# The end part of a two-layer kernel: attention outputs read in place, heads by token halves, and the rank products moved around the routing

**Profile.** How to read it: one execution, slowest core, us unless ns; L and a number is a source line. 1 busy time by engine, 2 the same in 40 slices (tenths; PEclk the granted TensorE clock), 3 DMA queues, 4 the chain that set the end, 5 groups by cost and what they waited for, 6 DMA issues and landing times.

```text
span 1504.5 us, 30988 instructions
## 1 busy us (share of the span) xinstructions
PE 1418.8 (94%) x8757; PEld 1201.9 (80%) x8757; DVE 948.3 (63%) x2727; ACT 898.1 (60%) x2714; POOL 576.2 (38%) x680
## 2 busy tenths in 40 slices
PE   4989998889999989799999999999999998999997
PEld 4855556777777767699999999999999997888865
DVE  6435326777777783388888888888888873333333
ACT  3011125777777773488888888888888884222221
POOL 2100001333233336777767776777777730000000
PEclk9997999999999999899999999999999999999999
DMA  6701653544445436778888888888888883355101
GB/s 175 281 11 57 212 178 128 168 155 154 139 139 168 140 112 203 258 255 285 287 286 289 289 292 284 287 286 281 289 282 286 280 266 113 113 166 178 45 1 56
DMA packets 233320, 296.13 MB, mean 197 GB/s; under 512 B 29146, under 2 KB 170010, under 8 KB 233266
## 3 DMA queue, kind: packets, MB, share of 16 engines
q1 hardware_dynamic: 202066, 190.72, 38.6%
q0 software_dynamic: 31200, 104.73, 21.0%
HBM read 232.39 MB, written 61.95 MB: 196 GB/s over the span
## 4 chain that ended last, share of the span: by engine, by line
PE 74%; ACT 11%; DVE 9%; issue 3%; DMA 1%; SPq 1%; ACTq 0%; DVEq 0%
PE PS L619 63%; PE PS L616 11%; ACT x1T L1155 4%; ACT x1T L1180 4%; DVE stat L1375 3%; ACT M_ L1072 2%; DVE R_ L1372 1%; DVE x1T L1372 1%; ACT R_ L1072 1%; DVE A_ L1372 1%; ACT A_ L1072 1%; DVE A_ L1369 1%; DMA scratch_vn<-M_ 1%; DVE A_ L1654 1%; SPq L300 1%
## 5 line engine op out<-in xcount | busy, mean ns | idle before, releaser
L619 PE MATMUL PS<-R_ 128*128 128x512 f32 (+3 forms) x2952 | 721.3, 389 | 27.1 <-DVE R_ L1372 20.1
L619 PEld LDWEIGHTS PS<-R_ 128*128 128x128 f32 (+2 forms) x2952 | 530.9, 195 | 129.7 <-issue 18.5
L1072 ACT ACTIVATE M_<-PS 128x512 f32<-128x512 f32 (+2 forms) x490 | 270.8, 554 | 177.9 <-PE PS L616 102.1
L616 PE MATMUL PS<-cst,M_ 128*128 128x128 f32 x1632 | 253.1, 278 | 29.8 <-DVE A_ L1654 21.4
L616 PEld LDWEIGHTS PS<-cst,M_ 128*128 128x128 f32 x1632 | 200.6, 143 | 69.3 <-issue 34.2
L549 POOL TENSOR_TENSOR x1T<-x1T 128x512 f32<-128x512 f32 x80 | 102.8, 1285 | 383.7 <-DVE x1T L1372 383.7
L571 POOL DMA_INDIRECT A_<-scratch_kT,idc x212 | 207.4, 978 | 61.5 <-issue 53.3
L619 PE MATMUL PS<-M_ 128*128 128x128 f32 (+1 forms) x1408 | 227.1, 305 | 0.4 <-ACT M_ L1072 0.4
L1372 DVE TENSOR_TENSOR R_<-A_,R_ 128x288 fp32r<-128x288 f32 (+2 forms) x312 | 172.0, 552 | 78.4 <-ACT R_ L1072 78.1
L1694 DVE CUSTOM_DVE_ANT_0 M_<-PS,M_ 128x544 f32<-128x544 f32 x256 | 184.3, 720 | 37.6 <-issue 30.3
L1072 ACT ACTIVATE R_<-A_ 128x288 fp32r<-128x288 f32 (+2 forms) x312 | 157.9, 512 | 76.6 <-PE PS L619 61.7
(11 more groups left out here) (106 smaller groups left out, 1123.7 us busy)
## 6 DMA issues: line engine op xcount, KB each, us to landing
A_<-scratch_kT SPq DMA_DIRECT2D x300, 128.0 KB
scratch_qT<-M_ SPq DMA_DIRECT2D x32, 512.0 KB, 3.0
M_<-scratch_qT SPq DMA_DIRECT2D x32, 512.0 KB
scratch_oT<-M_ SPq DMA_DIRECT2D x30, 512.0 KB
A_<-scratch_oT SPq DMA_DIRECT2D x8, 1920.0 KB, 10.6
A_<-scratch_kpad POOLq DMA_DIRECT2D x4, 2048.0 KB, 12.9
M_<-in_L_cond_k_cache SPq DMA_DIRECT2D x8, 1024.0 KB, 6.8
scratch_kT<-A_ SPq DMA_DIRECT2D x8, 1024.0 KB, 5.0
```

Source lines behind the costliest of these rows:

```text
L616: return nc.tensor.transpose(o, i, cst[0:rows, C_ID:C_ID + rows])
L619: return nc.tensor.matmul(o, l, r, start=start, stop=stop)
L1072: return nc.scalar.activation(o, i, ACT.Copy)
```

**Timings so far.**

| what | us |
|---|---|
| time, median of 3 executions | 1507.1 (1505.33 to 1508.32) |
| the profiled execution: its time | 1506.36 |
| the profiled execution: its span | 1504.5 |
| PE busy in the span | 1418.8 (94%) |
| DVE busy | 948.3 (63%) |
| ACT busy | 898.1 (60%) |
| GpSimd (POOL) busy | 576.2 (38%) |

**Computes.**

```python
# L1 attention: 32 batches x 32 tokens (1024 tokens), 32 query heads of 128, hidden 512
o = jnp.einsum('bhqk,bkhd->bqhd', probs, v_all)
o = o.reshape(bsz, seqlen, HQ * D)
h = jnp.einsum('bse,de->bsd', o, Wo)                      # 4096 -> 512
# L1 experts: 8 experts of rank 64, the two best by the gate
gate_probs = softmax(h @ gate_w.T)
weights, sel = top_k(gate_probs, 2); weights /= weights.sum(-1)
out = sum_e w_full[:, e] * (h @ lora_A[e].T @ lora_B[e].T)
x = x + out
```

**Change tried.**

- The last two batches' outputs are no longer copied by DMA from `M_` into `A_` beside the other 30; ACT and DVE split them straight from `M_` in operations of their own (`round_end`, `split_end`, semaphore `he_ok`), for every head.
- The eight banks of low-rank transposes go to all eight PSUM banks in the order 0, 2, 4, 6, 1, 3, 5, 7, instead of twice through banks 0 to 3. Head 0 is split ahead of them, and its products start bank by bank (first token half, then second).
- The last head goes by token halves too and signals every bank; ACT and DVE split each bank of the result when it is done; the gate waits bank by bank.
- The rank product 5 moves behind the transposes of the expert weights, 6 behind the first two spreads and 7 behind the next two; the spreads 4 to 7 stand around the first output block, and the order of ACT's and DVE's work follows.

The diff, without the declarations of semaphores:

```diff
@@ -264,15 +264,17 @@
         GU = 4
 
         A_OG, M_HD, M_LA, M_LB = 0, 16 * KB, 40 * KB, 88 * KB
-        M_AH, M_AL = 16 * KB, (32 * KB, 36 * KB, 64 * KB, 68 * KB)
+        M_AH, M_AL = (28 * KB, 32 * KB, 36 * KB, 56 * KB), (60 * KB, 64 * KB, 68 * KB, 84 * KB)
         M_RW, M_SP, A_H, A_ZF, A_LG = 112 * KB, 72 * KB, 0, 16 * KB, 24 * KB
 
         def group_weights(par, hh=None):
             t, o = ((M_, 64 * KB), (A_, 40 * KB))[par]
             return v(t, o, [HID, 4], [1, HID]) if hh is None else wide(t, o + hh * 512)
 
+        LORA_BANK = (0, 2, 4, 6, 1, 3, 5, 7)
+
         def hidden_split(n):
-            return (M_LA + (n - 4) * 1024) if n >= 4 else (56 * KB + n * 1024) if n < 2 else (104 * KB + (n - 2) * 1024)
+            return (M_LA + (n - 4) * 1024) if n >= 4 else (16 * KB + n * 1024) if n < 2 else (104 * KB + (n - 2) * 1024)
 
         block = ctx.enter_context(nc.Block())
 
@@ -456,11 +458,6 @@
                 sp.dma_start(v(A_, A_OG + par * 4096, [128, B - 2], [1, 128]),
                              dap(oT, g * 128, [[HQ * S, P], [P * HQ * S, B - 2], [1, 128]])).then_inc(hg_in[par], 16)
 
-            def heads_end(g, par):
-
-                sp.dma_start(v(A_, A_OG + par * 4096 + 128 * (B - 2), [128, 2], [1, 128]),
-                             v(M_, M_OT + g * 128, [HQ * S, 2], [1, 128])).then_inc(he_in[par], 16)
-
             sp.wait_ge(wo_out, 128)
             heads_weights(0, 0)
             for par in range(2):
@@ -471,15 +468,11 @@
             heads_weights(1, 1)
             sp.wait_ge(s_done, B * HK)
             heads(1, 1)
-            sp.wait_ge(o_cp, B * 2)
-            heads_end(0, 0)
-            heads_end(1, 1)
             with sp.Fori(1, HQ // 8) as i:
                 for par in range(2):
-                    sp.wait_ge(hl_ok, i * 8 + (4 * par - 4))
+                    sp.wait_ge(he_ok, i * 8 + (4 * par - 4))
                     heads_weights(i * 2 + par, par)
                     heads(i * 2 + par, par)
-                    heads_end(i * 2 + par, par)
             sp.wait_ge(tp_done, 136)
             sp.dma_start(v(x1T, 0, [HID, NT], [1, HID]), dap(x1d, 0, [[HID, P], [P * HID, NT], [1, HID]])).then_inc(x1_back, 16)
 
@@ -961,36 +954,46 @@
 
             pe.wait_ge(slot_in[0], 432)
             pe.wait_ge(slot_in[1], 496)
-            for n in range(2):
-                for j in range(4):
-                    if n:
-                        pe.wait_ge(lal_ok, j + 1)
-                    for k in range(4):
-                        last = tp(bank(j, P, k * P), raw(n, k, j, t=x1T))
-                    last.then_inc(tp_done, 1)
-
-
-            pe.wait_ge(o_cp, B * 2)
-            pe.wait_ge(lal_ok, 8)
-
-            def project_head(m, r, start, stop):
+            for k in range(8):
+                if k == 2:
+                    pe.wait_ge(pt_cp, B * HK)
+                    pe.wait_ge(o_cp, B * 2 - 1)
+                if k == 6:
+                    pe.wait_ge(ptt_cp, B * 2)
+                    pe.wait_ge(o_cp, B * 2)
+                for q in range(4):
+                    last = tp(bank(LORA_BANK[k], P, q * P), raw(k // 4, q, k % 4, t=x1T))
+                last.then_inc(tp_done, 1)
+
+
+            def project_head(m, r, start=False, halves=False, stop=False):
                 pe.wait_ge(hl_ok, m + 1)
+                if not halves:
+                    pe.wait_ge(he_ok, m + 1)
                 wh, wl, oh, ol = (M_HD + r * 3072 + a for a in (0, 512, 1024, 2048))
-                for j in range(NJ):
-                    for half in range(2):
-                        o = bank(j * 2 + half)
-                        mm(o, rounded(wh + j * P, P), rounded(oh + half * 512), start, False)
-                        mm(o, rounded(wl + j * P, P), rounded(oh + half * 512), False, False)
-                        last = mm(o, rounded(wh + j * P, P), rounded(ol + half * 512), False, stop)
-                last.then_inc(hd_done, 1)
-
-            project_head(0, 0, True, False)
-            project_head(1, 1, False, False)
+                order = [(j, half) for half in range(2) for j in range(NJ)] if halves else [(j, half) for j in range(NJ) for half in range(2)]
+                for n, (j, half) in enumerate(order):
+                    if start:
+                        if n == NJ:
+                            pe.wait_ge(he_ok, m + 1)
+                        pe.wait_ge(lal_ok, n + 1)
+                    o = bank(j * 2 + half)
+                    mm(o, rounded(wh + j * P, P), rounded(oh + half * 512), start, False)
+                    mm(o, rounded(wl + j * P, P), rounded(oh + half * 512), False, False)
+                    last = mm(o, rounded(wh + j * P, P), rounded(ol + half * 512), False, stop)
+                    if stop:
+                        last.then_inc(hd_done, 1)
+                if not stop:
+                    last.then_inc(hd_done, 1)
+
+            project_head(0, 1, start=True, halves=True)
+            project_head(1, 0)
             with pe.Fori(1, HQ // 2 - 1) as i:
                 for r in range(2):
-                    project_head(i * 2 + r, r, False, False)
-            project_head(HQ - 2, 0, False, False)
-            project_head(HQ - 1, 1, False, True)
+                    project_head(i * 2 + r, 1 - r)
+            project_head(HQ - 2, 1)
+            pe.wait_ge(he_ok, HQ)
+            project_head(HQ - 1, 0, halves=True, stop=True)
 
 
             def three(o, ah, al, bh, bl, start, stop):
@@ -999,14 +1002,14 @@
                 return mm(o, al, bh, False, stop)
 
             def hidden_in(half, j):
-                return rounded(M_AH + j * TOK + half * 512), rounded(M_AL[j] + half * 512)
+                return rounded(M_AH[j] + half * 512), rounded(M_AL[j] + half * 512)
 
             def gate(half):
 
-                pe.wait_ge(al_ok, half * 4 + 4)
                 if half == 0:
                     pe.wait_ge(rwl_ok, 1)
                 for j in range(NJ):
+                    pe.wait_ge(al_ok, half * 4 + j + 1)
                     last = three(bank(2 * half, rows=E1), rounded(M_RW + j * E1, E1), rounded(M_RW + (NJ + j) * E1, E1),
                                  *hidden_in(half, j), j == 0, j == NJ - 1)
                 last.then_inc(lgf_done, 1)
@@ -1049,21 +1052,24 @@
             for t in range(NT):
                 last = tp(bank(1, E1, t * E1), v(A_, A_LG + t * P, [1, P], rows=E1), E1)
             last.then_inc(lg_done, 1)
-            for n in range(3, 6):
-                ranks(n)
+            ranks(3)
+            ranks(4)
             weights_to_experts(1, E1)
-            ranks(6)
+            ranks(5)
             pe.wait_ge(ct_cp, 2)
             spread(0)
             spread(1)
-            ranks(7)
+            ranks(6)
             spread(2)
             spread(3)
-            for t in range(NT):
+            ranks(7)
+            spread(4)
+            spread(5)
+            tokens_out(0)
+            spread(6)
+            spread(7)
+            for t in range(1, NT):
                 tokens_out(t)
-                if t < 2:
-                    spread(4 + 2 * t)
-                    spread(5 + 2 * t)
 
 
         @block.scalar
@@ -1286,40 +1292,56 @@
             with act.Fori(1, B // 2 - 1) as i:
                 two_batches(i)
             two_batches(B // 2 - 1)
-            turned_tails(B // 2 - 1, 3)
-            output(B // 2 - 1, 3)
-
-
-            for n in range(2):
-                for j in range(4):
-                    act.wait_ge(tp_done, (32 + n) * 4 + j + 1)
-                    copy(rounded((M_LA, M_LB)[n] + j * 512), bank(j)).then_inc(lah_ok, 1)
-            copy(v(R_, M_RW - 16 * KB, [E1, NJ], [1, E1]), v(small, P + E0, [152, NJ], [1, E1])).then_inc(rw_ok, 1)
-
-
-            def round_head(g, par, hh, first=False):
-                m, r = g * 4 + hh, hh % 2
+
+
+            def round_weights(g, par, hh, first=False):
+                m, r = g * 4 + hh, (hh + 1) % 2
                 if hh == 0:
                     act.wait_ge(hg_in[par], (g - par) * 16 + 32)
                 if not first:
                     act.wait_ge(hd_done, m - 1)
-                o = M_HD + r * 3072
-                copy(rounded(o), group_weights(par, hh)).then_inc(hh_ok, 1)
-                if hh == 0:
-                    act.wait_ge(he_in[par], (g - par) * 8 + 16)
-                copy(rounded_blocks(o + 1024, B), v(A_, A_OG + par * 4096 + hh * S, [128, B], [1, S])).then_inc(hh_ok, 1)
-
-            for par in range(2):
-                for hh in range(4):
-                    round_head(par, par, hh, par == 0 and hh < 2)
+                copy(rounded(M_HD + r * 3072), group_weights(par, hh)).then_inc(hh_ok, 1)
+
+            def round_outputs(par, hh):
+                copy(rounded_blocks(M_HD + (hh + 1) % 2 * 3072 + 1024, B - 2),
+                     v(A_, A_OG + par * 4096 + hh * S, [128, B - 2], [1, S])).then_inc(hh_ok, 1)
+
+            def round_end(g, par, hh):
+
```

(104 more changed lines are left out.)

**After the run.** Run time went down by 1.3%.

| kernel | median us | range | executions |
|---|---|---|---|
| before, beside it | 1506.21 | 1504.72 to 1508.32 | 4 |
| changed | 1487.06 | 1485.68 to 1489.12 | 4 |

The ratio is 0.987 with a 95% interval of 0.9856 to 0.9883: the changed kernel is 19.15 us faster.

A forecast was written before the change was run, and what follows sets the result against it. TensorE was taken to bound the part that changes; savings of 4.5 + 1.8 + 5.6 + 7 us were summed to 19 to 20 us, giving 1487 us, with 1483 to 1493 holding 8 times in 10.

The forecast's parts named there:

- Ahead of the first head: Before head 0's products: splitting head 0 ahead of the low-rank transposes saves 4.5 us of waiting and 1.8 us of slow clock.
- Behind the last head: After the last head: splitting under its second half removes 3.3 us of waiting and some 2.3 us of slow clock.
- Behind the gate: From 1460 us to the last matmul: moved rank products fill waits, 8 us back less about 1 us.
- a new wait: In the part with the moved rank products: TensorE waits about 1 us for the split of the routing weights.
- The heads' own rate stays: In the 32 heads: rate unchanged, as the extra small ScalarE and VectorE operations fit under 24 matmuls.
- the way to a slower kernel that was named: In the heads: added operations fall behind TensorE, 1 us a head, 32 us in all, about 1519 us; slower 0.03.
- The sum of 19 to 20 us: Whole change: the savings 4.5 + 1.8 + 5.6 + 7 us, all on the path.

**Why the prediction was right.**

The cause of the 19.15 us (1506.21 to 1487.06, ratio 0.987 with 0.9856 to 0.9883) is that TensorE, the engine that sets the time of this part, stood still 12.1 us in the end part and now 0.2, and that its matmuls there, part of which ran at a slow clock behind such stops, now all run at a granted clock of 1.00, which gives 7.1 us more; the last 0.9 us are mostly short waits between the transposes ahead of the first head. All are read from one profile of each kernel, from the start of the last eight attention products to the last addition to the output: 255.45 us before, 235.44 after.

- **Ahead of the first head: 4.5 us of waiting and 1.8 us of slow clock were predicted.** The way to head 0 went from 9.17 to 4.41 us, 4.76 less. With head 0's split put back behind the low-rank banks, and TensorE waiting for all eight of them, the way was 9.15 us again, and the heads, at the slow clock at first, took 1.6 us longer: 6.3 us in all. Right in mechanism and nearly in size: the row that the 1.8 us were read from counts 23 matmuls in 7.10 us, but its weight loads are 24, so the slow clock there cost 1.7. Reading the last outputs in place is not the gain: alone in the kernel before it gave 1507.28 against 1508.02 us, with an interval of the ratio (0.9979 to 1.0004) that holds 1.
- **Behind the last head: 3.3 us of waiting and 2.3 us of slow clock were predicted.** The stretch from the first head to the routing's transposes fell by 7.60 us, of which 3.27 are the stop and 4.33 slow matmuls at both ends of the stretch; with the 1.6 to 1.8 us of the first head taken off, 5.8 to 6.0 remain here. Right for the two profiled executions. The step is weaker than it sounded: with the split alone put back, the stop returned (3.21 us) and the kernel's stretches grew by 3.37 us, not by 5.6, as the clock did not fall. So the wait is shown; its slow clock is shown for the kernel before, where two profiles with the old split have it, and isn't paid each time.
- **Behind the gate: 8 us back, less 1 us for a new wait, were predicted.** The stretches from the routing's transposes to the first spread and from there to the last addition fell by 2.54 and 5.11 us, 7.65, of which 4.9 are stops and 2.8 busy time. One rank product less ahead of the first spread, twelve matmuls or 2.7 us at the full rate, is the 2.54. With the old order put back alone the two grew by 6.57. The net 7 was near, but the new wait in it didn't come: TensorE idles 0.13 us ahead of the first spread in both kernels, and its first weight load there waits 0.56 us before and 0.54 after. With the three rank products alone moved one place forward the kernel lost 2.44 us; they had been named as the carriers of the whole, and the rest, 4.1 us, belongs to the places of the later spreads and the paired order of VectorE and ScalarE, which the prediction didn't count.
- **The heads' own rate stays, was the condition.** The 768 matmuls of the heads took 174.38 us with only the last head's split put back, 5.45 us a head, and 175.97 us in the kernel before, where the slow clock of the first head is 1.6 of it; with reading in place put into the kernel before they took 175.98 us. The added small operations cost the heads nothing that can be seen, and the way to a slower kernel that was named, 1 us a head, didn't open.
- **The sum of 19 to 20 us** stands against 20.01 us in the profiles, between the two ends just named, and 19.15 us of medians. Its terms, 4.5 + 1.8 + 5.6 + 7, make 18.9. That 1487 us was forecast and 1487.06 measured is luck to that digit: the four executions of the changed kernel alone lie 3.4 us apart.

The three parts put back one by one give 6.32 + 3.37 + 6.57 = 16.3 us, 3.7 less than 20.0. The profiles name the difference: the slow clock behind the last head that did not come in the run with the old split (16.46 less 13.92 us for 60 matmuls, 2.5), and the one behind the gate, where the run with the old order lost 1.1 us less to it than the kernel before. So the three places account for the gain.

**What to carry to other kernels.**

Where one engine sets the time, list its stops by the trace, and for each read the slow matmuls behind it as well: here 12 us of stops had 7 us of slow clock with them. A stop at a stage's border goes away when the last unit of one stage and the first of the next are cut so that the helpers' work on one half lies under the other, and when independent products are kept back to fill waits of a chain. Count the wait as sure and its clock as likely.

**What the runs showed of the hardware.**

TensorE's slow clock (a granted 0.50, 1.2 of 2.4 GHz) does not follow from the length of a stop alone. Of the same stop behind the last head, 3.27 us in two profiles and 3.21 in a third, the first two had a clock of about 0.5 for the next 5.7 us (14 matmuls in 5.67 and 5.78 us), and the third had 1.00 (25 in 5.59). A stop of 4.50 us ahead of the first head cost 1.6 us afterwards. One of 2.90 us behind the fourth spread cost 2.6 us in one profile (16 matmuls in 6.69 us) and 1.5 in another (5.60), against 4.07 us for sixteen of the same kinds at a clock of 1.00. And with three rank products moved forward the clock fell to 0.50 behind pauses of no more than 0.32 and 0.67 us that lay close together. What decides it in one execution stays open here. The Trainium skill, in "TensorE: Matmul & The Clock Gate", Part 1, says that one and the same kernel shows different numbers of slow matmuls at its start from run to run, by how the free-running clock monitor happens to stand at that moment. The profiles here fit that as far as they go, with 0 to 2.6 us behind stops of 2.9 to 4.5 us; they are one execution each of different kernels and look at stops in mid-kernel, so they do not show the monitor's part in it.

TensorE's transposes did not bring the clock down either: the 32 ahead of the first head of the changed kernel took 3.66 us, and the granted clock was 1.00 there and in the heads behind them.
